# Second layer's query-key weight products: even and odd heads issued turn about in the two row halves of TensorE

**Trace summary.** How to read it: one execution, slowest core, us unless ns; L and a number is a source line. 1 busy time by engine, 2 the same in 40 slices (tenths; PEclk the granted TensorE clock), 3 DMA queues, 4 the chain that set the end, 5 groups by cost and what they waited for, 6 DMA issues and landing times.

```text
span 215.7 us, 3897 instructions; the slowest of 8 cores (213.2 to 215.7 us)
## 1 busy us (share of the span) xinstructions
PE 197.4 (91%) x1380; PEld 164.9 (76%) x1380; DVE 164.5 (76%) x336; ACT 131.4 (61%) x253; POOL 81.9 (38%) x100
## 2 busy tenths in 40 slices
PE   5769999999999998999879999888998999999994
PEld 1659976789988895667757779687798989868884
DVE  0265988787784898885987956948679998999882
ACT  2125785675470689664568765644287799958750
POOL 0030723444240111660527674664204508944100
PEclk9999999999999999999999999969999999999999
DMA  5997560000033000000251330312200000000001
GB/s 92 233 237 179 177 176 6 5 0 5 0 97 100 0 0 3 0 2 0 55 131 49 97 100 0 99 41 71 86 5 0 3 0 0 0 3 2 0 0 49
DMA packets 15289, 11.33 MB, mean 53 GB/s; under 512 B 3541, under 2 KB 13327, under 8 KB 15271
## 3 DMA queue, kind: packets, MB, share of 16 engines
q1 hardware_dynamic: 15271, 11.10, 19.6%
HBM read 10.83 MB, written 0.26 MB: 51 GB/s over the span
## 4 chain that ended last, share of the span: by engine, by line
PE 63%; DVE 18%; ACT 6%; issue 5%; DMA 4%; POOL 1%; SPq 1%; ACTq 0%; DVEq 0%
PE banks L75 12%; PE banks L77 11%; PE banks L76 11%; PE banks L550 6%; PE banks L520 5%; PE banks L502 5%; DMA x<-in_x 4%; PE banks L443 3%; DVE x_mx L1441 2%; DVE f_hl L1749 2%; DVE x_prob L1448 2%; DVE x_rs L1454 1%; DVE kp_l L1500 1%; PE banks L613 1%; DVE bn L1413 1%
## 5 line engine op out<-in xcount | busy, mean ns | idle before, releaser
L1885 POOL TENSOR_TENSOR x_prob<-x_prob,x_ri 128x308 f32<-128x308 f32 x32 | 22.0, 707 | 34.2 <-DVE x_ri L1456 34.2
L1749 DVE TENSOR_TENSOR f_hl<-f_h,f_hh 128x512 fp32r<-128x512 f32 x32 | 31.2, 985 | 2.4 <-ACT f_hh L1314 1.8
L1307 ACT ACTIVATE f_h<-banks,f_cols 128x256 f32<-128x256 f32 (+1 forms) x48 | 24.4, 544 | 10.1 <-PE banks L77 9.8
L1878 POOL TENSOR_TENSOR f_w_l<-raw,f_w_h 128x512 fp32r<-128x512 f32 x16 | 21.1, 1321 | 11.9 <-ACT f_w_h L1081 11.9
L75 PE MATMUL banks<-f_hh,f_w_h 128*128 128x256 f32 (+1 forms) x58 | 20.4, 352 | 1.5 <-DVE f_hl L1749 0.8
L1115 ACT COPY x_pT<-banks 77x512 f32<-77x512 f32 x32 | 17.1, 583 | 7.2 <-PE banks L502 7.1
L75 PE MATMUL banks<-xh,f_w_h 128*128 128x256 f32 (+1 forms) x58 | 20.2, 348 | 0.8 <-ACT f_h L1182 0.4
L76 PE MATMUL banks<-f_hl,f_w_h 128*128 128x256 f32 (+1 forms) x58 | 19.3, 333 | 0.0
L76 PE MATMUL banks<-xl,f_w_h 128*128 128x256 f32 (+1 forms) x58 | 19.3, 333 | 0.0
L77 PE MATMUL banks<-f_hh,f_w_l 128*128 128x256 f32 (+1 forms) x58 | 19.2, 331 | 0.0
L502 PE MATMUL banks<-ident,x_prob 128*77 128x128 f32 x128 | 18.5, 286 | 0.7 <-POOL x_prob L1885 0.4
(11 more groups left out here) (241 smaller groups left out, 507.0 us busy)
## 6 DMA issues: line engine op xcount, KB each, us to landing
raw<-in_L_ffn_W SPq DMA_DIRECT2D x8, 512.0 KB, 4.0
wo<-in_L_xattn_Wo SPq DMA_DIRECT2D x2, 512.0 KB, 7.8
raw<-in_L_xattn_Wk SPq DMA_DIRECT2D x2, 384.0 KB, 6.2
raw<-in_L_xattn_Wv SPq DMA_DIRECT2D x2, 384.0 KB, 7.1
raw<-in_L_xattn_Wq SPq DMA_DIRECT2D x2, 256.0 KB, 7.9
f_h<-in_L_ffn_up_w SPq DMA_DIRECT2D x1, 512.0 KB, 7.9
f_h<-in_L_ffn_down_w SPq DMA_DIRECT2D x1, 512.0 KB, 5.2
raw<-in_L_xattn_Wq SPq DMA_DIRECT2D x1, 512.0 KB, 6.5
```

The costliest lines, as they stand in the source:

```text
L1307: last = S_.activation(h1[:, s % RING1, hs], bank(s % 2, P, hs.stop - hs.start, hs.start), ACT.Relu, bias=cols[:, c:c + 1])
L1749: V.tensor_tensor(hl1[:, b], h1[:, b], hh1[:, b].bitcast(F32), ALU.subtract).then_inc(M["h_lo"], 1)
L1878: G.tensor_tensor(lo[0:rows, ws], raw[0:rows, s, piece * BANK:(piece + 1) * BANK], hi[0:rows, ws].bitcast(F32), ALU.subtract).then_inc(RAW ...
L1885: G.tensor_tensor(prob[:, j % 3, hs], prob[:, j % 3, hs], ri[:, j % 2, hs].unsqueeze(2).broadcast_to([P, HALF, NK]), ALU.mult).then_inc(X[ ...
```

**Old kernel.**

- time, median of 3 runs: 216.9 us (216.41 to 217.47)
- profiled execution, its own time: 217.56 us
- its span, slowest core (of 213.2 to 215.7): 215.7 us
- PE busy: 197.4 us (91%)
- DVE busy: 164.5 us (76%)
- ACT busy: 131.4 us (61%)
- POOL (GpSimd) busy: 81.9 us (38%)
- chain that ended last, PE share: 63%
- chain, line 443 (the products of both layers): 3%

**Reference program.**

```python
def xattn(x, context, Wq, Wk, Wv, Wo, bo):       # 16 heads of 64
    q = split_heads(x @ Wq); k = split_heads(context @ Wk); v = split_heads(context @ Wv)
    attn = softmax(einsum('bhid,bhjd->bhij', q, k) * 64 ** -0.5)
    out = einsum('bhij,bhjd->bhid', attn, v)
    return merge_heads(out) @ Wo + bo

x = x + xattn(layernorm(x), ctx_768, ...)         # layer 0
x = x + moe(layernorm(x), ...)                    # 16 experts, top 4, and a shared one
x = x + xattn(layernorm(x), ctx_768, ...)         # layer 1 ("second layer")
x = x + attention_and_experts(layernorm(x), ...)  # one-head attention, 8 gated experts
```

**Patch.** In the second layer, `fused` is replaced by `fused_turns`, which makes the eight products of a half (two calls' worth) with even and odd heads alternating: even into bank b, odd into bank b + 1. The first eight are all made in the last attention slot, in banks 0 and 1, behind one more wait (that ACT has read bank 1); the other eight in one go at the start of `f0`, in banks 2 and 3, ahead of `keys_ahead(0)`. The products, their banks and the order of ACT and DVE are as before, and so is the whole first layer.

```diff
+            def fused_turns(half, b):
+
+                pe.wait_ge(K["wqT_sb"], 2 + half + 1)
+                pe.wait_ge(K["wkT_sb"], 2 + half + 1)
+                for i in range(HALF):
+                    m = HALF * half + i
+                    for odd in range(2):
+                        r = slice(DH * odd, DH * (odd + 1))
+                        last = T.matmul(bank(b + odd, CD, P, i * P), wkT[r, m * CD:(m + 1) * CD], wqT[r, m * P:(m + 1) * P],
+                                        start=True, stop=True)
+                        if i == HALF - 1:
+                            last.then_inc(K["f_psum"], 1)
+
...
                 if k == 9:
-                    fused(1, 0, 0)
+                    pe.wait_ge(K["wqT_sb"], 2 + 2)
+                    fused_turns(0, 0)
...
             def f0():
                 f0_tokens_T(0)
-                fused(1, 1, 1)
-                fused(1, 2, 2)
+                fused_turns(1, 2)
                 keys_ahead(0)
                 f0_tokens_T(1)
-                fused(1, 3, 3)
                 f0_logits()
```

**After the run.** The kernel now needs 0.73% more time.

The changed kernel took 218.78 us (median of 6 runs, 218.14 to 219.33), the kernel before 217.37 us beside it (6 runs, 216.41 to 217.6). The ratio, estimated from all runs and not from the two medians, is 1.0073, with a 95% interval of 1.0045 to 1.0100: slower by 1.4 us, where 0.8 us less had been forecast. Ratios and counts of cores here leave out two executions in a slower state, in which one die showed a lower clock: one of the changed kernel's second set of runs, and one of the kernel with a single matmul added.

What follows compares the result with a forecast made beforehand. TensorE was taken to bound the kernel from 68.97 us on; 0.45 + 1.04 - 0.45 us, less some 0.2 us for waits, left about 0.8 us: 216.9 - 0.8 = 216.1 us, between 215.2 and 217.1.

Steps and rivals of the forecast that it cites:

- products issued turn about in the two row halves overlap: Second layer's products: turns bring 0.06 to 0.07 us a record; both groups take 2.2 us, not 3.64 us.
- some 0.8 us would be left at the logits: Before the router's logits: 0.45 + 1.04 - 0.45, less some 0.2 us for waits, leaves about 0.8 us.
- an idle time of about 0.45 us ahead of them: Logits must wait about 0.45 us for ACT's copy of the tokens, which the last call used to hide.
- 0.25 us was forecast with the waits taken off: Second token transposes start 0.4 to 0.5 us sooner; some 0.2 us goes to waits on the high parts.
- this gain would last to the end: From the logits to the kernel's end: the 0.8 us should last, 216.9 - 0.8 = 216.1 us.
- all behind the logits moves up alike: Behind the logits: router, relu and keys all move up alike, keeping the 0.8 us gain.
- the other side that the prediction named: Turns don't overlap, switches cost, first transposes and normalisation slip a microsecond: 217.9 us; slower by over 0.5% given 0.08.

**Why the prediction was wrong.**

The main cause of the slower time is TensorE's clock. The change makes the work between the second layer's first products and the router's logits shorter and leaves an idle time in it. On about a third of the cores (18 of 48 in six runs) this is followed by 3.4 us at half clock (granted 0.50, 1.2 GHz) near 74 us, which the kernel before doesn't have (one core of 200 shows a mean clock like theirs, and that one was not slow). It costs about 1.4 us on such a core, and the metric is the slowest of eight. With two 512-column matmuls, which nothing reads, put where TensorE would have stood idle ahead of the logits, and nothing else altered but a wait for their operand, the kernel took 216.74 us beside 217.52 us before (ratio 0.9965), against 1.0073 for the changed kernel.

- **That products issued turn about in the two row halves overlap: right.** 0.06 to 0.07 us a record was forecast, 1.1 us for sixteen; both groups of sixteen take 1.05 us, or 2.1 us for what took 3.64 us.
  TensorEngine Tiling (Array Packing) in the Trainium skill, under Key Properties, says that different tiles can load weights and multiply in parallel, and under Gotcha 1 that different row tiles write to different PSUM banks. The trace agrees with the first, at 1.05 us against 1.56 us for sixteen records where the halves met only once; the banks weren't tried.
- **That some 0.8 us would be left at the logits, with an idle time of about 0.45 us ahead of them: right.** From first product to logits it is 4.50 us and was 5.28 us. The call of 1.04 us gave way to 0.44 us of idle time, as forecast, and the second token transposes end 0.2 us sooner, where 0.25 us was forecast with the waits taken off.
- **That this gain would last to the end: too high by 0.3 us, even where the clock stays up.** From first product to the end such a core took 145.3 us before and 144.8 us after. The 0.3 us is given back before ACT's copy of the keys, about 5 us behind the start of the expert part: with the clock kept up by the two added matmuls, it takes 10.56 us from the first product to that copy, and it took 11.05 us before, 0.5 us more.
- **That all behind the logits moves up alike: this step failed.** It took TensorE's rate as given. A matmul of 512 columns that took 0.23 us took 0.43 us between 74.4 and 77.8 us, so that the way from the first expert matmul to the keys' copy took 6.38 us where it takes 4.99 us at full clock. The range ended at 217.1 us and left this out; so did the other side that the prediction named, a cost of switching row halves and banks, of which 1.05 us for sixteen records leaves no sign.
  TensorE: Matmul & The Clock Gate in the Trainium skill, under What's actually happening, says that a hardware block sets the clock ratio by how busy TensorE has been recently, and that K is either 4 or 8 of 8. The rows agree with the two values: the granted clock is 0.50 inside the stretch and 1.00 outside it.
- **Why not every core.** Every core whose trace shows the stretch near 74 us (six, in three profiles) also shows one near 142 us, and the others show the later one alone or neither. What picks the cores isn't shown; they differ from execution to execution. With eight cores, some core is nearly always among them: in all six runs of the comparison the slowest core had a mean clock of 0.984, which is what two such stretches make.
- **How the sizes add up.** From first product to end, a core with both stretches takes 147.8 us, and the slowest core of the profile before, with the later one alone, 146.8 us: 1.0 us more. The measured loss is 1.4 us (1.0 to 2.2 by its interval), and with both kernels run again it was 0.4% (0.1 to 0.7%), or 0.9 us. How much of it is that more cores have the later stretch too (28 of 48 against 95 of 200) isn't shown.

What it takes for the clock to fall was narrowed, not settled. With the products in the changed kernel's places but not turn about (1.56 us and not 1.05 us a group), the idle time before the logits is the same (0.45 us), and no core of 80 fell twice (ratio 1.0019): so the idle time alone isn't enough. With the two added matmuls 3 us further ahead, and the idle time left as it is, the clock also stayed up (0 of 80, ratio 0.9974). With one matmul where TensorE would have stood idle, 12 of 72 cores fell twice, against 23 of 72 in the changed kernel run beside it. PE's busy time doesn't order these kernels: from 70 to 74 us it was 3.64 us with one matmul added, where cores fell, and 3.54 us with the products not turn about, where none did. Turns in both groups without an idle time and without added work weren't run, so it isn't shown that the idle time is needed.

**What to carry to other kernels.**

When TensorE's work in a mixed stretch of small products, transposes and short waits is made shorter, ask what the clock will do in the dense stretch behind it: 0.8 us saved here put 3.4 us of that at half rate on a third of the cores. Look at the granted clock of every core, and at the mean clock of the slowest core over all runs, before explaining a loss by waits. Idle time that can't be used otherwise can carry matmuls into a free bank: two of them, 0.46 us in an idle time of that length, turned 1.0073 into 0.9965, while one lowered the share of cores only by half.

**What the runs showed that was not expected.**

- The longest idle piece was 0.44 us, and PE was busy for 3.41 of 4 us from 70 to 74 us, and still the clock fell to half. Under A second HAM failure mode: psum-queue depth-cycling, TensorE: Matmul & The Clock Gate in the Trainium skill tells of a kernel whose frequent micro-idles between groups of matmuls make the clock swing between the two levels; the trace agrees, in that no long gap was needed.
- Added matmuls in the path cost less than their own length. Two of them behind the first sixteen records took 0.66 us of the chain, but the expert matmuls start only 0.2 us later, counted from the first product (74.47 - 68.71 = 5.76 us against 74.12 - 68.55 = 5.57 us): both pairs of token transposes took 0.15 us less of the chain each, and a wait of 0.13 us ahead of the keys went.
- The stretches add up. On full-clock cores it is 144.8 us from first product to end in the changed kernel, 146.4 us with the later stretch and 147.8 us with both. Whole spans are a coarser measure, since they hold the loads at the start: on full-clock cores they are 213.3 us in the mean with the two matmuls added (43 cores) and 214.0 us in the kernel before on the same chip (94 cores), 0.7 us apart where the count from the first product gives 0.5 us.
